# Splitting the activations for the projections of a local attention on VectorE instead of GpSimd

### Which function is being tuned?

```python
def _layer(x, wqkv, qs, ksc, wo, lg, lb, w1, b1, w2, b2):
    h = shift_token(x)
    qkv = h @ wqkv                          # (b, n, 128) @ (128, 3*512)
    q, k, v = jnp.split(qkv, 3, axis=-1)
    q, k, v = (to_heads(q), to_heads(k), to_heads(v))
    q = l2norm(q) * qs
    k = l2norm(k) * ksc
    q, k = rotary_xpos(q, k)
    o = local_attention(q, k, v)            # windows of 64, each sees itself and the one before
    o = o.transpose(0, 2, 1, 3).reshape(b, n, INNER)
    x = x + o @ wo
    ...                                     # layer norm, gated MLP
for l in range(DEPTH):                      # DEPTH = 2
    x = _layer(x, wqkv[l], ...)
```

### Which lines change?

The two operations of the split move from GpSimd to VectorE. There they come in each round between `reciprocal(1, i)` and `maxima(0, i + 1)`. The first one becomes a `tensor_copy` with fp32r output; on GpSimd it was an addition of a tile of zeros, and that tile, its memset and its semaphore are gone. The semaphores that the split waits for and signals, and the two buffers, stay as they were.

```diff
@@ -1013,7 +1013,6 @@
         ss = sb("ss", [P, 2 * LH])
         lg = sb("lg", [P, 2 * LH])
         r = sb("r", [P, X, 2 * LH])
-        zero = sb("zero", [P, 1])
         qT = sb("qT", [P, NP, P])
         kT = sb("kT", [P, NP, HALO + X * P])
         v = sb("v", [P, X, CH])
@@ -1029,7 +1028,7 @@
         s_ps = ps("s_ps", (P, 2, CH))
         v_ps, ta_ps, tb_ps, o_ps = ps("v_ps"), ps("ta_ps"), ps("tb_ps"), ps("o_ps")
 
-        ready, zeroed = sem("lready"), sem("zeroed")
+        ready = sem("lready")
         zt_hi, zt_ready = sem("zt_hi"), sem("zt_ready")
         qk_ready, qk_copied, sq_ready, summed, ss_ready, lg_ready, r_ready = (
             sem("qk_ready"), sem("qk_copied"), sem("sq_ready"), sem("summed"), sem("ss_ready"), sem("lg_ready"), sem("r_ready"))
@@ -1280,6 +1279,16 @@
 
         @block.vector
         def _(dve):
+            def split_tile(t):
+                if not real(t):
+                    return
+                if t >= 2:
+                    dve.wait_ge(v_ready, t - 1)
+                z = m.Z[:, zoff(t):zoff(t) + P]
+                dve.tensor_copy(zt[:, t % 2, 0, :], z).then_inc(zt_hi, 1)
+                dve.wait_ge(zt_hi, t + 1)
+                dve.tensor_tensor(zt[:, t % 2, 1, :], z, zt[:, t % 2, 0, :].bitcast(F32), ALU.subtract).then_inc(zt_ready, 1)
+
             def turn_cos(t):
 
                 if not real(t):
@@ -1356,6 +1365,7 @@
                 squares(i + 2)
                 turn_cos(i + 2)
                 reciprocal(1, i)
+                split_tile(i + 5)
                 maxima(0, i + 1)
                 carry_halo(i + 1)
                 rotate(i + 2)
@@ -1372,16 +1382,6 @@
                 pool.wait_ge(rs_ready[e], t + 1)
                 p = pb[:, e, :, :]
                 pool.tensor_tensor(p, p, rs[:, e, :].unsqueeze(2).broadcast_to([P, NP, P]), ALU.mult).then_inc(pn_ready[e], 1)
-
-            def split_tile(t):
-                if not real(t):
-                    return
-                if t >= 2:
-                    pool.wait_ge(v_ready, t - 1)
-                z = m.Z[:, zoff(t):zoff(t) + P]
-                pool.tensor_tensor(zt[:, t % 2, 0, :], z, zero[:, :].broadcast_to([P, P]), ALU.add).then_inc(zt_hi, 1)
-                pool.wait_ge(zt_hi, t + 1)
-                pool.tensor_tensor(zt[:, t % 2, 1, :], z, zt[:, t % 2, 0, :].bitcast(F32), ALU.subtract).then_inc(zt_ready, 1)
 
             def turn_sin(t):
 
@@ -1396,13 +1396,10 @@
                 pool.tensor_tensor(o[:, :, :, lo], q[:, :, :, hi], table(1, t % TILES, lo), ALU.mult)
                 pool.tensor_tensor(o[:, :, :, hi], q[:, :, :, lo], table(1, t % TILES, hi), ALU.mult).then_inc(sin_done, 1)
 
-            pool.memset(zero[:, :], 0.0).then_inc(zeroed, 1)
-            pool.wait_ge(zeroed, 1)
             for i in ROUNDS:
                 turn_sin(i + 2)
                 normalise(0, i)
                 normalise(1, i)
-                split_tile(i + 5)
 
 
 def add_mlp(nc, m, layer, out=None, meanwhile=None):
```

### Where does the old version spend its time?

The page is one execution under the profiler, slowest core; times in us unless marked ns, Lnnn a source line. Parts: engine busy times, 40 slices in busy tenths (PEclk is TensorE's granted clock), DMA queues, the critical chain, the costliest instruction groups (busy, mean ns, idle before and its releaser), DMA issues. The chain is left out here.

```text
span 2134.1 us, 41071 instructions
## 1 busy us (share of the span) xinstructions
PE 2017.8 (95%) x15349; PEld 1558.2 (73%) x15413; DVE 1510.1 (71%) x2638; ACT 1560.1 (73%) x3955; POOL 931.3 (44%) x748
## 2 busy tenths in 40 slices
PE   6799999999999999999999998799998889999978
PEld 3678787787877778777787873588886458888735
DVE  6766667666676666766667664788886668888857
ACT  3577677776777767777677764799997449999952
POOL 3433333333333333333333332577773247777610
PEclk9899999999999999999999998799999899999989
DMA  3010000000001000000101001011110101111101
GB/s 114 2 19 16 16 13 14 17 17 16 12 15 16 19 16 11 16 16 16 19 11 16 16 16 57 21 31 31 33 35 14 52 16 26 31 31 32 29 1 40
DMA packets 88153, 50.17 MB, mean 24 GB/s; under 512 B 69858, under 2 KB 73356, under 8 KB 87380
## 3 DMA queue, kind: packets, MB, share of 16 engines
q1 hardware_dynamic: 87956, 47.54, 9.7%
HBM read 28.65 MB, written 2.36 MB: 15 GB/s over the span
## 5 line engine op out<-in xcount | busy, mean ns | idle before, releaser
L737 ACT ACTIVATE p32A<-scA,nm 128x896 f32<-128x896 f32 (+3 forms) x256 | 244.6, 956 | 249.8 <-DVE nm L829 244.5
L900 POOL TENSOR_TENSOR qh<-qf,zero 128x512 fp32r<-128x512 f32 x128 | 133.3, 1042 | 522.6 <-DVE qf L799 522.6
L827 DVE TENSOR_TENSOR scA<-scA,nat 128x128 f32<-128x128 f32 x256 | 76.8, 300 | 291.9 <-PE scA L538 288.8
L829 DVE TENSOR_REDUCE nm<-scA 128x1 f32<-128x896 f32 (+3 forms) x256 | 262.3, 1025 | 8.8
L908 POOL TENSOR_TENSOR ot<-oh,rb 64x1024 f32<-64x1024 f32 x64 | 152.9, 2390 | 246.4 <-DMA rb<-denominators 246.3
L751 ACT ACTIVATE ptA<-turned 128x512 f32<-128x512 f32 (+3 forms) x512 | 245.7, 514 | 12.1 <-PE turned L576 12.1
L576 PE MATMUL turned<-ident,p32A 128*128 128x128 f32 x1664 | 248.0, 278 | 1.0 <-ACT ptA L751 1.0
L1197 ACT ACTIVATE pb_l<-s_ps_l,nm_l,r_l 128x128 f32<-128x128 f32 x512 | 230.9, 489 | 10.1 <-DVE nm_l L1330 10.1
L576 PEld LDWEIGHTS turned<-ident,p32A 128*128 128x128 f32 x1664 | 186.3, 140 | 68.9 <-issue 65.3
L588 PE MATMUL po<-ptA,v 128*64 128x256 f32 (+1 forms) x1804 | 230.5, 365 | 0.0
L1374 POOL TENSOR_TENSOR pb_l<-pb_l,rs_l 128x512 f32<-128x512 f32 x128 | 160.4, 1253 | 128.5 <-DVE rs_l L1336 128.5
(11 more groups left out here) (210 smaller groups left out, 5461.1 us busy)
## 6 DMA issues: line engine op xcount, KB each, us to landing
rb<-denominators SPq DMA_DIRECT2D x63, 256.0 KB, 3.9
vs_l<-v_l SPq DMA_DIRECT2D x126, 128.0 KB, 2.3
X<-in_xT_dram SPq DMA_DIRECT2D x1, 2048.0 KB
tab_of<-in_rot_dram SPq DMA_DIRECT2D x2, 1024.0 KB
out_dram<-X SPq DMA_DIRECT2D x8, 256.0 KB, 2.0
w<-in_qkv_dram SPq DMA_DIRECT2D x1, 1536.0 KB, 8.4
w<-in_wqkv_dram SPq DMA_DIRECT2D x2, 768.0 KB
denominators<-rcp SPq DMA_DIRECT2D x63, 4.0 KB
```

The lines of the kernel that those rows point to most:

```text
L737: act.activation(dst, all_scores(s, t), ACT.Exp, bias=nm[:, s, u % 2:u % 2 + 1], accum_out=den[:, e, t:t + 1]).then_inc(exp_done[s], 1)
L829: dve.tensor_reduce(nm[:, s, u % 2:u % 2 + 1], all_scores(s, t), AX.XY if t == 4 else AX.X, ALU.max, negate=True).then_inc(mx_ready[s], 1)
```

### How fast was the old version?

| | |
|---|---|
| median of three runs | 2132.23 us (2130.17 to 2135.91) |
| the profiled execution, its time | 2135.91 us |
| the profiled execution, its span | 2134.1 us |
| TensorE, busy | 2017.8 us (95%) |
| ScalarE, busy | 1560.1 us (73%) |
| VectorE, busy | 1510.1 us (71%) |
| GpSimd, busy | 931.3 us (44%) |

### What was expected?

ScalarE sets the pace before; after the change VectorE's loop of about 9.1 us does, costing about 0.35 us per round over 64 rounds, so 22 us. Predicted 2153 us, between 2131 and 2166 in 8 of 10 cases.

### What happened to the run time?

The kernel now needs 0.87% more time.

The changed kernel takes 2151.8 us (median of four runs, 2149.67 to 2155.02), the kernel before on the same chip 2134.07 us. The ratio is 1.0087, with a 95% interval of 1.0065 to 1.0108: slower by 17.7 us. The profiled execution has a span of 2152.8 us, against 2134.1.

What follows compares the result with a forecast made beforehand.

Steps and rivals of the forecast that it cites:

- it sets the pace: In the two local attentions, ScalarE paces the rounds: busy 99.4 of 100 us, VectorE 88.7, GpSimd 74.3.
- the split would fit by itself: VectorE's only large gap in a round, 0.70 us ahead of the first row maxima, would hold the split.
- the copy at 0.15 us and the subtraction at 0.2: Split's two operations on VectorE: estimated durations, scaled down from a 128x512 product of about 0.55 us.
- the maxima 0.64 us later: VectorE's first row maxima start 0.64 us later, after a subtraction ending near 1442.8, behind GpSimd's operation that holds until 1442.58.
- a later wait of about 0.2 us: Later in the round, a wait of about 0.2 us absorbs part of the delay; sine products hand on the rest.
- the forecast had 9.1: VectorE's loop in the local attentions becomes about 9.1 us and takes the pace from ScalarE; a round was 8.67 us.
- 0.35 on average: Local attentions: loss of about 0.35 us per round, on average over 64 rounds.
- the forecast of 22: Total loss over the 64 rounds of the local attentions: 22 us, at about 0.35 us per round.
- the saving on GpSimd: GpSimd loses the split's work in the local attentions, but is off the path: worth almost nothing.
- counter-case: Subtraction gets ahead of GpSimd, split fits the gap, rounds with held-up rotation shorten: about 2127 us; faster by over 0.3%: 0.08.
- the engines take turns when both have two operands in SBUF: VectorE and GpSimd alternate by whole instructions; the split's subtraction waits for GpSimd's L1374, ending near 1442.8.

### Why was the prediction right, and where its reasons were too narrow?

**The main cause.** The change costs 17.7 us (2134.07 to 2151.8, ratio 1.0087) because VectorE's new subtraction is dispatched 0.07 us after GpSimd has begun a 1.04 us operation, a normalisation of probabilities that the reciprocal right in front of the split releases. VectorE then waits that operation out. The subtraction takes 1.12 us, where it takes 0.29 with GpSimd idle. The row maxima behind it come 1.36 instead of 0.88 us after the start of the reciprocal, VectorE becomes busy 98.00 us in 100 with no idle time left in a round, and its list of work sets a round of 9.03 us where ScalarE had set one of 8.67. Two runs isolate this. With the kernel before left whole and a useless copy and subtraction put at that place in VectorE's list, the ratio was 1.0099 and the subtraction took 1.12 us. With a row sum of the same tile instead of the subtraction, VectorE did not wait (0.28 us) and the ratio was 1.0010. It is neither the amount of VectorE's work nor the split's place in the chain of the projections, but the wait for GpSimd.

**What bounds the stage.** The prediction read from ScalarE's 99.4 busy us in 100 that it sets the pace, and from VectorE's gap of 0.70 us that the split would fit by itself. Both hold. With GpSimd's second normalisation made to wait for the split, and its second sine product for the scaled row maxima, the kernel with the whole split on VectorE took 2126.7 us, ratio 0.9971, and ScalarE was busy 99.62 us in 100.

**The size of the delay.** The prediction put the copy at 0.15 us and the subtraction at 0.2; with GpSimd idle they take 0.22 and 0.29, and the next operation starts 0.47 us after the copy does. It had the maxima 0.64 us later; they were 0.48 us later. This is because it took the reported end of the subtraction for the start of the maxima, which start 0.08 us before that end, and put the end of the subtraction 0.2 us behind GpSimd's where it was 0.15. It let a later wait of about 0.2 us absorb part. That wait, 0.19 us for the scores ahead of the second row maxima, is indeed gone, but only 0.11 us came back between the start of the rotation and the end of the normalisation of k: 4.58 us before (1442.96 to 1447.54), 4.47 after (1446.07 to 1450.54). The remaining 0.36 us is the step from 8.67 to 9.03, where the forecast had 9.1. From its own 9.1 the prediction should have had 0.43 us per round, or 27.5 us over 64 rounds; it counted 0.35 on average and gave no reason for the smaller number. That it came so near (2153 us against 2151.8) is in part luck, as this step made up for a loop that it had put too long. The mean over four rounds went from 8.74 to 9.08 us; 0.34 times 64 is 21.8 us, close to the forecast of 22, but from the first to the last reciprocal the trace grew by 17.8 us only. The first layer lost about what its rounds say (10.1 us); the second lost 6.0, as rounds at its start and end became shorter, one of them from 10.62 to 9.00 us. Why that round did is not traced.

**GpSimd's relief.** The prediction called the saving on GpSimd worth almost nothing, since it is off the path. That is too short, in two ways. In the kernel before, the rotation in 13 of 64 rounds came behind GpSimd's split and took 1.48 us instead of 1.22; this is what the prediction itself named in its counter-case, and with the split gone from GpSimd no rotation is held up. The other is a cost. GpSimd's own split had delayed its sine products: they started 1.51 us after the rotation, and without the split 1.37 us after it, and so they meet other operations of VectorE. In the changed kernel this is hidden, because VectorE's second row maxima no longer wait 0.19 us for the scores and come earlier after the rotation as well: the product that scales them still starts 0.13 us ahead of the second sine product (1448.55 against 1448.68). It showed when the subtraction alone was freed.

**The strongest counter-case was priced wrong.** The prediction said that if the subtraction got in ahead of GpSimd, the time would be about 2127 us. Two runs made it so, one with the split a step ahead of the reciprocal, one with GpSimd's second normalisation waiting for the split. The subtraction took 0.29 us in both, and the ratios were 1.0065 and 1.0060. A four-column product that scales the maxima now came 0.03 us behind the second sine product and took 1.29 us, and ScalarE waited 0.62 us for it; this was so in 33 or 34 of 128 cases instead of 8. Without it steady rounds took under 8.65 us as a rule, with it 9.14, or 9.34 where the halo is copied. Only with this turn put right as well did the kernel take 2126.7 us, ratio 0.9971, which is about the time that the counter-case had named. So the loss of the change is not one fixed wait that can be lifted: freeing it alone passes the wait on.

**The kind of operation.** The prediction read that the engines take turns when both have two operands in SBUF. On VectorE's side that is too narrow: an fp32 copy with one operand, put where the subtraction had stood, waited and took 1.05 us, and a `tensor_scalar` of 16 columns took 1.02 us just behind the start of a normalisation. A row sum of 128x128 did not wait (0.28 us), and nor did the addition of the attention's output, which has one operand in PSUM (0.58 us for the two of them, though a sine product began 0.22 us after their start). The Trainium skill, page "SBUF — State Buffer", section "Who interferes with whom", has VectorE and GpSimd share a pair of ports as an exclusive lock held for a whole instruction; it counts `tensor_tensor` with two SBUF inputs, and `copy`, `cast` and `tensor_scalar` in their two-port modes, among those that contend, and `tensor_reduce` on trn2 never. The traces agree in each of these: 1.12, 1.05 and 1.02 us against 0.28 us. That the copy and the `tensor_scalar` ran in a two-port mode is not shown by any run here, only that they waited. The same section says that issue order decides who blocks; here 0.03 to 0.09 us decided over 1.1 us.

### What carries over to other kernels?

Before work moves to VectorE, look at what GpSimd starts in the same tenth of a microsecond: a gap that would hold the 0.3 us of the operation doesn't hold the whole 1.04 us of GpSimd's instruction as well. Right behind an instruction that releases GpSimd is a bad place for VectorE's work, unless it is of a kind that does not wait; here a row sum and an addition with one operand in PSUM did not. And removing work from GpSimd shifts the rest of its list against VectorE's, here by 0.14 us; look again at the short operations on the critical path, and order the two engines by a semaphore where a few hundredths of a microsecond decide.

### What was not expected of the hardware?

An operation of 128x4 took 1.29 us instead of 0.16 because it came 0.03 us too late, and one of 128x16 took 1.02 us instead of 0.17. The waiting engine gets its turn between two back-to-back instructions of the other: in the changed kernel the normalisation of k ends 0.55 us after the second sine product does, and GpSimd's next instruction, which started in the meantime, takes 1.49 us instead of 1.04. The fp32 copy, with one operand, waits as the subtraction does; the row sum of the same tile does not.
